# Fourth weight-piece sum moved to VectorE, GpSimd scaling order changed, scale chain over eight steps, transposing loads spread

**Profiler page.** One profiled execution on the slowest core, in us unless ns is written; L12 is line 12 of the kernel. 1 busy time (PEld: TensorE's weight loads), 2 busy tenths in 40 slices (PEclk: granted clock), 3 DMA queues, 4 the chain that ended last, 5 costly groups with the idle time before them and its releaser, 6 DMA issues.

```text
span 2023.0 us, 32884 instructions; the slowest of 8 cores (2013.6 to 2023.0 us)
## 1 busy us (share of the span) xinstructions
PE 1951.2 (96%) x9343; PEld 878.2 (43%) x9343; DVE 1020.6 (50%) x1796; ACT 850.4 (42%) x1334; POOL 614.8 (30%) x851
## 2 busy tenths in 40 slices
PE   7999999999999998889999999999999999999997
PEld 3444444444444443334344444444444444444443
DVE  2567787777877675554212355032651216521245
ACT  3567755676766665632232203413033240223312
POOL 3322233222223566463820006500048000282001
PEclk9999999999999999999999999999999999999998
DMA  9946563667555374469932467321873208761123
GB/s 154 176 160 181 169 178 106 168 173 210 167 154 145 107 183 118 123 167 226 217 107 73 88 220 181 94 84 33 259 192 100 73 11 208 193 149 65 52 84 124
DMA packets 205787, 287.02 MB, mean 142 GB/s; under 512 B 111808, under 2 KB 150976, under 8 KB 203392
## 3 DMA queue, kind: packets, MB, share of 16 engines
q1 hardware_dynamic: 201712, 263.53, 47.4%
q0 software_dynamic: 3904, 21.40, 6.7%
HBM read 220.03 MB, written 60.82 MB: 139 GB/s over the span
## 4 chain that ended last, share of the span: by engine, by line
PE 79%; POOL 8%; issue 4%; SPq 3%; DMA 2%; DVE 2%; ACT 2%; DVEq 0%; POOLq 0%; ACTq 0%
PE r L911 11%; PE r L690 10%; PE r L807 10%; PE r L783 9%; PE r L946 7%; PE o L911 5%; PE o L946 4%; POOL mem L634 3%; PE r L890 3%; PE pt L911 3%; PE psc L911 3%; PE r L857 2%; SPq L359 2%; PE o L837 2%; PE psc L946 2%
## 5 line engine op out<-in xcount | busy, mean ns | idle before, releaser
L618 POOL TENSOR_SCALAR lnc<-lnc 128x1 f32<-128x1 f32 x64 | 14.3, 223 | 790.5 <-DVE lnc L1352 735.1
L807 PE MATMUL r<-wts,mem 128*128 128x512 bf16 x1024 | 244.3, 382 | 7.9 <-DMA cols<-bfc 6.2
L911 PE MATMUL r<-mem,wts 128*128 128x512 bf16 x1024 | 237.2, 386 | 13.4 <-ACT wts L1101 13.4
L783 PE MATMUL r<-wts,mem 128*128 128x512 bf16 x1000 | 238.9, 382 | 0.0
L690 PE MATMUL r<-mem,wts 128*128 128x512 bf16 x1008 | 229.4, 381 | 1.9 <-ACT mem L1041 1.9
L946 PE MATMUL r<-mem 128*128 128x512 bf16 x736 | 218.9, 379 | 2.4 <-DMA mem<-wpj_s 2.4
L1313 DVE TENSOR_TENSOR mem<-wts,mem 128x512 bf16<-128x512 bf16 x192 | 78.2, 423 | 274.3 <-ACT mem L1101 227.6
L600 POOL TENSOR_SCALAR cols<-cols 128x1 f32<-128x1 f32 x128 | 28.7, 224 | 511.1 <-ACT mem L1050 510.9
L1253 DVE SCALAR_TENSOR_TENSOR mem<-mem,cols,r 128x512 bf16<-128x512 bf16 x224 | 157.3, 744 | 31.3 <-PE r L857 30.1
L1095 ACT ACTIVATE mem<-mem,lnc 128x1024 f32<-128x1024 f32 (+1 forms) x33 | 40.0, 1214 | 301.1 <-POOL lnc L624 301.1
L567 POOL TENSOR_SCALAR mem<-mem,cols 128x128 bf16<-128x128 bf16 x240 | 146.7, 623 | 52.6 <-DVE mem L1152 40.6
(11 more groups left out here) (142 smaller groups left out, 3228.3 us busy)
## 6 DMA issues: line engine op xcount, KB each, us to landing
mem<-wpj_s SPq DMA_DIRECT2D x108, 512.0 KB, 4.6
mem<-WfcT SPq DMA_DIRECT2D x64, 512.0 KB, 5.6
mem<-WpjT SPq DMA_DIRECT2D x64, 512.0 KB, 6.1
og_s<-mem SPq DMA_DIRECT2D x128, 128.0 KB, 5.9
mem<-xin SPq DMA_DIRECT2D x32, 512.0 KB, 7.0
wts<-wo_s SPq DMA_DIRECT2D x32, 512.0 KB, 6.1
y<-mem SPq DMA_DIRECT2D x31, 512.0 KB, 4.0
mem<-Wo SPq DMA_DIRECT2D x16, 512.0 KB, 5.7
```

Source lines behind the costliest of these rows:

```text
L783: mm = e.matmul(out=R[0][:], lhsT=x0[:, k * 512 + c * 128:k * 512 + (c + 1) * 128], rhs=wv[:, h * 4096 + k * 512:h * 4096 + (k + 1) * 512] ...
L807: mm = e.matmul(out=R[1][:], lhsT=x0[:, k * 512 + c * 128:k * 512 + (c + 1) * 128], rhs=wg[:, h * 4096 + k * 512:h * 4096 + (k + 1) * 512] ...
L911: mm = e.matmul(out=bank[o % 4][:], lhsT=wfc[:, k * 4096 + o * 128:k * 4096 + (o + 1) * 128], rhs=x1T[t % 2][:, k * 512:(k + 1) * 512], st ...
```

**Old kernel.**

- time, median of 2 runs: 2032.55 us (2030.36 to 2034.73)
- the profiled execution, its own time: 2024.52 us
- its span on the slowest core (the 8 cores: 2013.6 to 2023.0): 2023.0 us
- PE (TensorE) busy: 1951.2 us, 96%
- DVE (VectorE) busy: 1020.6 us, 50%
- ACT (ScalarE) busy: 850.4 us, 42%
- POOL (GpSimd) busy: 614.8 us, 30%
- granted TensorE clock, mean of the slowest core: 0.990

**Task.**

```python
# attention, per head, chunks of 64: S = state
o = q_g @ S + tril(q_g @ k_intra.T) @ v ;  S = S * exp(b_last) + k_state.T @ v
x = layernorm(x + (rms(o) * silu(x @ Wg)) @ Wo)
# feed-forward
scale = max(abs(W)) / 127 ;  Wq = clip(round(W / scale), -128, 127) * scale
lin(x, W, A, B) = x @ Wq.T + b + 2 * (x @ A.T) @ B.T
y = layernorm(x + lin(gelu(lin(x, W_fc, A_fc, B_fc)), W_proj, A_proj, B_proj))
```

**Patch.**

`combine` on GpSimd keeps its first three sums; the fourth is made by VectorE (`pair_sum`) at the end of the odd piece's step, into a buffer of its own, `cx`, from which it is stored. In the second part GpSimd takes all eight `rstd1` of a pair and then does its eight `x1`. The three steps of the scale chain stand at the last maximum's step, 3 after it and 6 after it (before: 0, 1 and 2), with the second of its transfers at 4 after it, and the quantised pieces start at step 56 (before: 54). The four transposing loads of tile a of the next pair are issued at ring loads 12, 14, 16 and 18 (before: 12 to 15).

```diff
--- before.py
+++ after.py
@@ -82,7 +82,7 @@
         steps[g].append(len(kinds))
         kinds.append((kind, n))
 
-    free = [g for g in range(54, NS) if g not in T1_AT][:N_Q]
+    free = [g for g in range(56, NS) if g not in T1_AT][:N_Q]
     maxima = [("af", n) for n in range(32)] + [("ap", n) for n in range(32)]
     copies = [("wo", n) for n in range(16)] + [("bf", n) for n in range(4)] + [("bp", 0)]
     done = {"wo": 0, "bf": NS, "bp": NS}
@@ -102,7 +102,7 @@
                 kind, n = maxima.pop(0)
                 put(g, kind, n)
                 if n == 31:
-                    done["bf" if kind == "af" else "bp"] = g + 3
+                    done["bf" if kind == "af" else "bp"] = g + 8
     assert not maxima and not copies, (maxima, copies)
     assert free[32] > next(g for g in steps if any(kinds[p][0] == "bp" for p in steps[g])) > done["bp"]
     return kinds, steps
@@ -261,6 +261,7 @@
         wst = [f32(37888, 1024), f32(39936, 1024), f32(53248, 1024), f32(35840, 1024)]
         qb = [mem[:, a:a + 1024] for a in (41984, 43008, 55296, 56320)]
         cb = [mem[:, a:a + 1536] for a in (51200, 57344)]
+        cx = [mem[:, a:a + 1024] for a in (58880, 59904)]
         lor = mem[:, 44032:49152]
         wgk2, t1a, msk0 = mem[:, 49152:50176], mem[:, 50176:50688], mem[:, 50688:51200]
 
@@ -341,13 +342,15 @@
                 if kind == "qp":
                     k, odd = n // 2, n % 2
                     if odd:
-                        e.wait_ge(s["gp_cb"], 4 * (k + 1))
+                        e.wait_ge(s["ve_cx"], k + 1)
                     else:
                         e.wait_ge(s[sem], val)
                     v = wpj_s.rearrange("p (m c) -> p m c", m=7)
                     e.dma_start(out=v[:, 2 * odd:2 * odd + 2, k * 512:(k + 1) * 512],
-                                in_=qb[slot].rearrange("p (m c) -> p m c", m=2)).then_inc(s["qs%d" % slot], 16)
+                                in_=(cx[k % 2] if odd else qb[slot]).rearrange("p (m c) -> p m c", m=2)
+                                ).then_inc(s["qs%d" % slot], 16)
                     if odd:
+                        e.wait_ge(s["gp_cb"], 3 * (k + 1))
                         e.dma_start(out=v[:, 4:7, k * 512:(k + 1) * 512],
                                     in_=cb[k % 2].rearrange("p (m c) -> p m c", m=3)).then_inc(s["qc%d" % (k % 2)], 16)
                     return
@@ -401,7 +404,7 @@
                         e.wait_ge(s["ve_scl"], 8 * key + 1)
                         e.dma_start(out=row[0:1, 0:128], in_=col(C_T1),
                                     allow_slow_non_contiguous=True).then_inc(s["sc_dma"], 16)
-                    if g == STEP_OF[last] + 2:
+                    if g == STEP_OF[last] + 4:
                         e.wait_ge(s["ve_scl"], 8 * key + 4)
                         e.dma_start(out=col(C_T2), in_=row[0:1, 0:128],
                                     allow_slow_non_contiguous=True).then_inc(s["sc_dma"], 16)
@@ -492,10 +495,10 @@
                 for m in range(4, 28 if p + 1 < NP else 24):
                     load_ring(p, m)
                     if p + 1 < NP:
-                        if m in (12, 13, 14, 15):
+                        if m in (12, 14, 16, 18):
                             if m == 12:
                                 e.wait_ge(s["ve_sm"], 80 * p + 32)
-                            load_og(a + 2, m - 12)
+                            load_og(a + 2, (m - 12) // 2)
                         if m in (19, 20, 21, 22):
                             if m == 19:
                                 e.wait_ge(s["ve_sm"], 80 * p + 64)
@@ -583,8 +586,6 @@
                     e.tensor_tensor(out=c[:, 512:1024], in0=b11, in1=b22, op=ALU.add).then_inc(s["gp_cb"], 1)
                 else:
                     e.tensor_tensor(out=c[:, 1024:1536], in0=b21, in1=b11, op=ALU.subtract).then_inc(s["gp_cb"], 1)
-                    e.wait_ge(s["gp_cb"], 4 * k + 3)
-                    e.tensor_tensor(out=qb[odd], in0=qb[odd], in1=qb[even], op=ALU.add).then_inc(s["gp_cb"], 1)
 
             parts = [(STEP_OF[("qp", 2 * k + 1)] + 1 + part, k, part) for k in range(16) for part in range(2)]
             e.wait_ge(s["kfcl"], 16)
@@ -647,13 +648,12 @@
                     for j in range(4):
                         for t in (a - 2, b - 2):
                             rstd(8 * (p - 1) + 2 * j + t % 2 + 1, lc2(t, j), "ve_a2", "gp_v2", "gp_nr", "gp_r2")
-                for j in range(4):
-                    rstd1(a, j)
-                for j in range(4):
-                    x1(a, j)
-                    rstd1(b, j)
-                for j in range(4):
-                    x1(b, j)
+                for t in (a, b):
+                    for j in range(4):
+                        rstd1(t, j)
+                for t in (a, b):
+                    for j in range(4):
+                        x1(t, j)
             for j in range(4):
                 for t in (NT - 2, NT - 1):
                     rstd(8 * (NP - 1) + 2 * j + t % 2 + 1, lc2(t, j), "ve_a2", "gp_v2", "gp_nr", "gp_r2")
@@ -1190,11 +1190,20 @@
                 if hf == 0:
                     e.wait_ge(s["qs%d" % slot], 16 * (val - 1))
                     if n >= 36:
-                        e.wait_ge(s["gp_cb"], 4 * ((n - 36) // 2 + 1))
+                        e.wait_ge(s["ve_cx"], (n - 36) // 2 + 1)
+                        e.wait_ge(s["gp_cb"], 3 * ((n - 36) // 2 + 1))
                 e.wait_ge(s["pe_lo"], 2 * n + 2)
                 e.scalar_tensor_tensor(out=qb[slot][:, hf * 512:(hf + 1) * 512],
                                        in0=wst[p % 4][:, hf * 512:(hf + 1) * 512], scalar=MAGIC,
                                        op0=ALU.subtract, in1=R[2 + hf][:], op1=ALU.add).then_inc(s["ve_mg"], 1)
+
+            def pair_sum(k):
+
+                even, odd = out_slot(piece_of("qp", 2 * k))[0], out_slot(piece_of("qp", 2 * k + 1))[0]
+                e.wait_ge(s["ve_mg"], 2 * (32 + 2 * k + 2))
+                if k >= 2:
+                    e.wait_ge(s["qs%d" % odd], 16 * (out_slot(piece_of("qp", 2 * k + 1))[1] - 1))
+                e.tensor_tensor(out=cx[k % 2], in0=qb[odd], in1=qb[even], op=ALU.add).then_inc(s["ve_cx"], 1)
 
             e.memset(wgk2, 0.0).then_inc(s["ve_z"], 1)
             e.memset(vt[0], 0.0).then_inc(s["ve_z"], 1)
@@ -1268,9 +1277,11 @@
                         e.wait_ge(s["ql%d" % (p % 4)], 16 * (p // 4 + 1))
                         e.tensor_reduce(out=col(C_AM + n), in_=wst[p % 4], op=ALU.max, axis=AX.X,
                                         apply_absolute_value=True).then_inc(s["ve_am"], 1)
+                if quantised(g) is not None and KINDS[quantised(g)][0] == "qp" and KINDS[quantised(g)][1] % 2 == 1:
+                    pair_sum(KINDS[quantised(g)][1] // 2)
                 for key, last in ((0, ("af", 31)), (1, ("ap", 31))):
-                    if STEP_OF[last] <= g <= STEP_OF[last] + 2:
-                        scales(key, 2 * (g - STEP_OF[last]))
+                    if g in (STEP_OF[last], STEP_OF[last] + 3, STEP_OF[last] + 6):
+                        scales(key, 2 * (g - STEP_OF[last]) // 3)
 
             def bn(sem, c0, src, hf):
                 e.bn_stats(out=lnc[:, c0 + 6 * hf:c0 + 6 * hf + 6],
```

More of the change, by code:

```diff
@@ L41 @@
 ve_z ve_nb ve_t1 ve_b ve_scm ve_kt ve_st ve_og ve_q ve_am ve_scl ve_mg ve_ms
-ve_wo ve_bn ve_ag ve_sm ve_pj ve_b2 ve_a2
+ve_wo ve_bn ve_ag ve_cx ve_sm ve_pj ve_b2 ve_a2
 ac_v ac_g ac_e ac_l ac_eq ac_ss ac_pc ac_mg ac_h ac_xb ac_y
```

**Outcome.** Change in run time: -2.4%.

The changed kernel takes 1983.08 us (median of 11 runs), the kernel before 2030.48 us (median of 10). The ratio is 0.976, with a 95% interval of 0.9746 to 0.9773. The change is faster by 2.4%, and the time lies 2 us under the forecast range of 1985 to 2015 us.

A forecast was written before the change was run, and what follows sets the result against it. TensorE, busy for 96% of the span, was taken to bound the kernel, so only its waits could be given back. 17 + 13 + 6 + 2 = 38 us, less a tenth, 34 us, gave 1998 us, range 1985 to 2015.

The forecast's parts named there:

- the term for slower matmuls behind the waits: Second part: fc after the gap ran 16 matmuls in 6.39 us, usually 3.45; 2.9 us more, counted twice, 6 us.
- The waits named were the ones that mattered: State update waits 21.9 us for VectorE's merge in attention steps; fc waits 13.4 us behind the bf16 copies in second part.
- 17 of the 21.9 us by the sum, the rest perhaps by the wider scale chain: Attention steps: 17 us of the state update's 21.9 us waits counted as gained; the wider scale chain may add the rest.
- Merge would still wait for the third sum: Attention steps: merge waits for GpSimd's third sum, released about 2.1 us earlier, nearly as much as TensorE's longest wait there.
- About 17 us of idle time given back in the attention steps, 15 in the second part: TensorE waits given back: 17 us at the state update; 13 us at fc and 2 us at ring loads.
- A tenth (4 us) off for waits that come up in place of the old ones: Whole kernel: a tenth taken off the 38 us for new waits replacing old ones, leaving 34 us.
- the way to the other side: Attention steps: VectorE's added sum delays the next merge by up to 1.4 us in 16 pairs; about 2023 or 2045 us.
- The start of the sum: Whole kernel: the time before the change, from which the forecast took 34 us to reach 1998 us.

**Why the prediction was right about the waits and too small in its sum.**

The main cause of the 2.4% is that GpSimd's fourth sum left the path to TensorE's state update. With that sum alone put back on GpSimd the kernel took 2006.44 us, 0.9869 of the time before against 0.976 for the whole change: 0.0109 of 2030 us, 22 us. The order of GpSimd's layer norm work comes second: with the old order alone put back the kernel took 2002.3 us (0.9846), so 17.5 us. The other parts together (wider scale chain, later start of the weight pieces, spread loads) gave about 6 us (0.9789 with them undone), anything from 2 to 10 us by the interval. The three add to 45 of 49 us.

The forecast was 1998 us, within 1985 to 2015; measured were 1983.08 us. The step that failed is the term for slower matmuls behind the waits: the forecast gave it 6 us, all in the second part, and nothing in the attention steps, with no reason given. After the change TensorE was busy 14.0 us less with the same 9343 matmuls on core 6, and 12.6 us less in the mean of the six cores whose records are complete in both profiles, 8.3 us of it in the attention steps. Its steps one by one, with core 6 compared with itself (span 2023.0 us before, 1975.1 us after):

- *The waits named were the ones that mattered: right.* The state update's waits went from 21.9 to 0.9 us and those of the feed-forward matmul from 13.4 to 0.9 us.
- *17 of the 21.9 us by the sum, the rest perhaps by the wider scale chain: right.* In the mean of the eight cores the state update waits 1.1 us after the change, 19.7 us with the sum alone put back, and 4.3 us with scale chain, start and loads put back: 18.6 us and 3.2 us.
- *Merge would still wait for the third sum, but be released about 2.1 us earlier, which covers TensorE's wait: right.* VectorE's idle time behind GpSimd in the last quarter of the attention steps fell from 40.3 to 17.9 us, not to zero, and TensorE waits almost no more. So a wait of VectorE need not vanish to stop costing time.
- *About 17 us of idle time given back in the attention steps, 15 in the second part: right.* TensorE's idle time fell by 18.8 us there and by 15.1 us here.
- *Slower matmuls behind the waits: this step missed.* The forecast counted them in the second part alone, twice 2.9 us, and there TensorE's busy time fell by 6.8 us on core 6, by 4.3 us in the mean of the six cores. It gave the attention steps no such term. There the same 4479 matmuls took 7.2 us less on core 6. The rows of the kernel before show why. TensorE on core 6 before (start us, us, line [idle before, releaser]):

```profile
793.76 1.18 PE L857 MATMUL r<-mem 128*128 128x512 bf16 x2 [2.11 <-DVE mem L1195]
794.73 3.07 PE L783 MATMUL r<-wts,mem 128*128 128x512 bf16 x8
...
798.05 1.90 PE L807 MATMUL r<-wts,mem 128*128 128x512 bf16 x8
...
827.97 0.38 PE L857 MATMUL r<-mem 128*128 128x512 bf16 x1 [2.11 <-DVE mem L1195]
828.57 0.38 PE L857 MATMUL r<-mem 128*128 128x512 bf16 x1 [0.22 <-DVE mem L1195]
828.78 1.89 PE L783 MATMUL r<-wts,mem 128*128 128x512 bf16 x8
...
833.87 0.59 PE L857 MATMUL r<-mem 128*128 128x512 bf16 x2
```

and that core's stretches before (the granted clock is the third column from the end):

```profile
790.00:810.00 20.00, 16.05 (x75) 6.61 (x74) 10.71 (x21) 9.87 (x16) 15.23 (x20) 0.91 0.55 145
...
850.00:870.00 20.00, 17.54 (x82) 6.98 (x80) 10.66 (x19) 11.75 (x22) 9.83 (x14) 0.91 0.45 121
870.00:890.00 20.00, 18.03 (x81) 7.64 (x82) 9.44 (x17) 5.09 (x11) 7.79 (x9) 0.91 0.46 130
```

and after:

```profile
420.00:440.00 20.00, 19.36 (x89) 8.52 (x90) 12.33 (x19) 10.72 (x19) 2.76 (x6) 0.91 0.63 177
...
790.00:810.00 20.00, 20.00 (x100) 8.78 (x99) 14.43 (x24) 15.05 (x26) 8.52 (x14) 1.00 0.38 117
```

Behind the first wait of 2.11 us eight matmuls take 3.07 us where eight take 1.90 a little later; TensorE has dropped from 2.4 to 1.2 GHz for a while. Three stretches at 0.91 lack 0.09 x 20 = 1.8 us each, 5.4 us together; after the change all twelve stretches of 20 us from 690 to 930 us stand at 1.00. One low stretch is new on this core, at 420 us, behind the new wait for copied rows, and takes 1.8 us back, so the clock accounts for 3.6 of the 7.2 us here. Some of the rest is the restart: two matmuls of the state update that each stand behind a wait count 0.38 us each, two in a run 0.59 us together. How much that makes in all was not measured. With the sum put back on GpSimd the clock of core 6 fell again, to 0.91 in two stretches and to 0.95 and 0.97 in two more, and waits and slow matmuls both returned. The Trainium skill's page "TensorE: Matmul & The Clock Gate", Part 1, says that the throttled clock is the default and that activity releases it; the trace agrees so far that each of these low stretches holds a wait of TensorE.
- *A tenth (4 us) off for waits that come up in place of the old ones: about right, but made up for.* The first low-rank product waits 2.7 us for its copied rows on core 6, with the 1.8 us of low clock behind it. The scale chain's own gain, which the sum left out, paid for it: with chain, start and loads as before, one wait of 4.4 us stood at the scale chain, where VectorE idled 5.4 us for a transfer.
- *VectorE's added sum delays the state update (the way to the other side): did not happen.* The sum takes 0.74 us. Computed twice, it lengthened the attention part by 2.0 us in the mean of the eight cores, not by the 12 us that 16 sums on the path would cost. The Trainium skill's page "GPSIMD Engine Reference", section "Engine selection", advises VectorE for elementwise sums, with GpSimd some 2 times slower at two inputs; here it is 2120 against 739 ns, 2.9 times.
- *The start of the sum.* The forecast took its terms from a profiled execution of 2024.52 us and subtracted them from a median of 2032.55 us. The two profiled executions differ by 41.4 us, the medians by 47.4 us (by the ratio, 49 us). The profiled execution of the kernel before was a quick one: its eight cores average 2018.9 us at a clock of 0.991, and those of five executions timed with the experiments (2030 to 2036 us) 2023.0 to 2027.9 us at 0.989 to 0.990. So its rows show less than the usual loss; which waits were longer in the others stays open.

Put together for core 6: 32 us of waits forecast, 33.9 us of idle time measured; 6 us of slower matmuls forecast, 14.0 measured; and the tenth taken off, 4 us, was not lost on balance.

**What to carry to other kernels.**

A wait of TensorE can cost more than its length, though not each one does: price the waits with the matmuls behind them, by comparing their durations with those of the same line elsewhere, at every such wait and not only where the chain shows a long piece. An engine at 30% busy (GpSimd here) can still hold the path, when a long operation that nobody is in a hurry for stands ahead of a short one that is waited for; moving it to an engine with slack, or behind the short ones, gives the time back. Check a clean removal against idle and busy time apart, on cores with all their records in both profiles.

**What the runs showed of the hardware that was not expected.**

The length of a wait alone did not tell whether TensorE's clock fell. On core 6 before the change one wait of 2.11 us was followed by eight matmuls in 3.07 us, and another of 2.11 us, 34 us later, by eight in their usual 1.89 us. A wait of 1.75 us was followed by 32 matmuls in 8.76 us, where 16 take 3.61 us elsewhere:

```profile
874.77 0.38 PE L857 MATMUL r<-mem 128*128 128x512 bf16 x1 [1.75 <-DVE mem L1195]
875.36 0.38 PE L857 MATMUL r<-mem 128*128 128x512 bf16 x1 [0.22 <-DVE mem L1195]
875.58 8.76 PE L690 MATMUL r<-mem,wts 128*128 128x512 bf16 x32
```

A sum on VectorE stretched beside an addition on GpSimd. With GpSimd's scaling moved later it meets VectorE's sums for the next product. Core 6 after, VectorE and then GpSimd (start us, us):

```profile
996.97 0.42 DVE L1324 TENSOR_TENSOR mem<-wts,mem 128x512 bf16<-128x512 bf16 x1 [28.85 <-ACT mem L1101]
998.70 2.90 DVE L1324 TENSOR_TENSOR mem<-wts,mem 128x512 bf16<-128x512 bf16 x2 [1.30 <-ACT mem L1101]
```

```profile
994.71 3.78 POOL L635 TENSOR_SCALAR mem<-mem,lnc 128x1024 f32<-128x1024 f32 x1
998.63 2.35 POOL L640 TENSOR_TENSOR mem<-mem 128x1024 f32<-128x1024 f32 x1
```

The sum beside the scaling (L635) took its usual 0.42 us. The next two, of which the first began 0.07 us behind the addition (L640), took 2.90 us in place of 0.84. The first of them ended after the addition, and took 2.56 us of the time. The Trainium skill's page "GPSIMD Engine Reference", section "Specifications", says that the two engines share their access to SBUF, with contention for VectorE instructions of two SBUF inputs; the trace agrees for the addition, and not for the scaling. Every core shows four such sums, one for each pair: 2.5 to 2.6 us in the first pair, 1.9 us in the others. Over the whole span of core 6 these sums took 84.3 us in place of 78.2, none of it long on TensorE's path: its waits for them are 1.1 us on core 4, in two places.
